# Decoder layer on one core: setup, self-attention and cross-attention parts in one block without barriers; odd key chunks as fp16 pairs; a new order in the second part

## The edit

The three blocks become one, and the barriers go. Weights are loaded into tensors where the fp16 parts overwrite the fp32 input chunk by chunk; the projection of batch 0 takes the chunks as they are split; Wo is bounded, scaled and split in rounds 0 and 1 of the attention; the maxima over partitions go through a TensorE transpose and a VectorE reduction instead of a GpSimd all-reduce. The tensors of the third part that are wanted first lie in the place of the attention's wqkv. The last two rounds of the attention are interleaved, by hand, with the first key and query steps of the third part. In the third part the odd key chunks are cut in high and low fp16 parts and multiplied in three fp16 products, and the steps of every engine stand in a new order.

Cut to its core:

```diff
-    with ctx:
-        ...
-        with ExitStack() as stage_ctx:
-            ...
-            block = stage_ctx.enter_context(nc.Block())
-        ...
-        block = ctx.enter_context(nc.Block())
+    shared["done"] = s_pte, s_qka, s_x1, s_x2lo
+    shared["attention"] = attention_sync, attention_gpsimd, attention_scalar, attention_vector, attention_tensor
...
+        block.sync(shared["attention"][0])
+        block.gpsimd(shared["attention"][1])
+        block.scalar(shared["attention"][2])
+        block.vector(shared["attention"][3])
+        block.tensor(shared["attention"][4])
...
+        def early():
+            sp.wait_ge(s_kv, batches)
+            sp.wait_ge(s_cst, 16 * (batches - 1))
+            sp.dma_start(shared["cx_all"], cx_dram[0, :, :]).then_inc(loaded["cx_loaded"], 16)
+            sp.wait_ge(s_x2st, 16)
+            sp.dma_start(shared["xn_all"], xn2_dram[0, :, :]).then_inc(loaded["xn_loaded"], 16)
...
+        def begin():
+            ...
+            for k in range(KC):
+                pe.wait_ge(s_wlo, k + 1)
+                for a, w in ((xnt_hi, wqkv_hi), (xnt_hi, wqkv_lo), (xnt_lo, wqkv_hi)):
+                    first, end = k == 0 and a is xnt_hi and w is wqkv_hi, k == KC - 1 and a is xnt_lo
+                    q0 = nc.tensor.matmul(acc[0][:, :], a[:, k, :], w[:, k, 0:BANK], start=first, stop=end)
+                    q1 = nc.tensor.matmul(acc[1][:, :], a[:, k, :], w[:, k, BANK:E], start=first, stop=end)
+                    kv = nc.tensor.matmul(scores[:, 0, :], a[:, k, :], w[:, k, E:NQKV], start=first, stop=end)
...
+        def output_low(k):
+            dve.wait_ge(s_wohi, k + 1)
+            nc.vector.scalar_tensor_tensor(wo_lo[:, k, :], in_o[k], wup[:, 1:2], wo_hi[:, k, :],
+                                           ALU.mult, ALU.subtract).then_inc(s_wolo, 1)
...
+            attend, output_projection = late["tensor"]
+            pe.wait_ge(s_pte, 8 * batches)
+            key_project(0, 0, True)
+            attend(batches - 1, 0)
+            attend(batches - 1, 1)
+            pe.wait_ge(s_qka, 2 * batches)
+            context_transpose(0, 0, True)
+            output_projection(batches - 1, 0, False)
+            key_project(0, 1, True)
+            output_projection(batches - 1, 1, False)
+            pe.wait_ge(s_x1, 2 * batches)
+            query_project(0, 0, True)
+            key_project(0, 2, True)
+            query_project(0, 1, True)
+            context_transpose(0, 1, True)
+            key_project(0, 3, True)
             walk(pe, run)
...
+            def key_low(b, s):
+                pool.wait_ge(S["kt_high"], 4 * b + s // 2 + 1)
+                nc.gpsimd.tensor_tensor(kxl[:, s // 2 % 2, :], kext[:, s % KRING, :], kxh[:, s // 2 % 2, :],
+                                        ALU.subtract).then_inc(S["kt_low"], 1)
...
+            def key_high(b, s):
+                act.wait_ge(S["kt_out"], 8 * b + s + 1)
                 if counts(8 * b + s + 1 - KRING):
                     act.wait_ge(S["a_full"], 8 * b + s + 1 - KRING)
+                nc.scalar.copy(kxh[:, s // 2 % 2, :], kext[:, s % KRING, :]).then_inc(S["kt_high"], 1)
...
-                pe.wait_ge(S["kt_out"], 8 * b + s + 1)
-                nc.tensor.matmul(ba[:, :], cxt[:, s, :], kext[:, s % KRING, :], start=(s == 0), stop=(s == NS - 1)).then_inc(S["a_full"], 1)
+                n = s // 2
+                if s % 2:
+                    pe.wait_ge(S["kt_high"], 4 * b + n + 1)
+                    nc.tensor.matmul(ba[:, :], cxt16[:, 0, n, :], kxh[:, n % 2, :], start=False, stop=False)
+                    nc.tensor.matmul(ba[:, :], cxt16[:, 1, n, :], kxh[:, n % 2, :], start=False, stop=False)
+                    pe.wait_ge(S["kt_low"], 4 * b + n + 1)
+                    nc.tensor.matmul(ba[:, :], cxt16[:, 0, n, :], kxl[:, n % 2, :], start=False, stop=(s == NS - 1)).then_inc(S["a_full"], 1)
+                else:
+                    pe.wait_ge(S["kt_out"], 8 * b + s + 1)
+                    nc.tensor.matmul(ba[:, :], cxt[:, n, :], kext[:, s % KRING, :], start=(s == 0), stop=False).then_inc(S["a_full"], 1)
```

More of the change, by code:

```diff
@@ new lines, in phase_attention @@
+    in_qkv = [wqkv[:, k + 2, :].bitcast(FP32) for k in range(KC)]
+    in_o = [wo[:, k + 2, :].bitcast(FP32) for k in range(KC)]
+    id32 = shared["id32"]
+    mask_sb = sb("mask_sb", [P, P])
+    cos_in = sb("cos_in", [P, DH])
+    sin_in = sb("sin_in", [P, DH])
+    cos_up = sb("cos_up", [P, DH])
+    sin_up = sb("sin_up", [P, DH])
+    wmax = sb("wmax", [P, 2])
+    wmax_all = sb("wmax_all", [P, 2])
+    wpow = sb("wpow", [P, 2])
+    wup = sb("wup", [P, 2])
+    scale_s = sb("scale_s", [P, 1])
@@ new lines, in phase_attention @@
+    xa = sb("xa", [P, E])
+    xn = sb("xn", [P, E])
+    xres = sb("xres", [P, E])
+    cx = sb("cx_in", [P, E])
+    cx_all = sb("cx_out", [P, CXW], FP16)
+    cdown = cx_all[:, 2 * E:2 * E + 2].bitcast(FP32)
+    kscale = cx_all[:, 2 * E + 2:CXW].bitcast(FP32)
+    cmax = sb("cmax", [P, 1])
+    call = sb("cmax_all", [P, 1])
+    cpow = sb("cpow", [P, 1])
+    cup = sb("cup", [P, 1])
+    x1 = shared["x1"]
+    stats = sb("stats", [P, 2, 6])
+    moments = sb("moments", [P, 2])
+    rstd = sb("rstd", [P, 1])
@@ new lines, in phase_attention @@
+    xn2 = sb("xn2", [P, E])
+    xn2_all = shared["xn2_all"]
+    stats2 = sb("stats2", [P, 2, 6])
+    mom2 = sb("mom2", [P, 2])
+    rstd2 = sb("rstd2", [P, 1])
+    at_hi = sb("at_hi", [P, KC, P], FP16)
+    at_lo = sb("at_lo", [P, KC, P], FP16)
+    pctx = ExitStack()
+    ctx.enter_context(pctx)
+    scores = pctx.enter_context(nc.psum_tensor("scores", [P, NJ, BANK], FP32))
+    acc = [pctx.enter_context(nc.psum_tensor(f"acc{n}", [P, BANK], FP32)) for n in range(4)]
+    s_xw = sem("x_weights")
@@ new lines, in phase_attention @@
+    s_vec = sem("x_vectors")
+    s_xmax = sem("wq_partition_max")
+    s_xspread = sem("wq_max_spread")
+    s_xpow = sem("wq_power_ready")
+    s_xwhi = sem("wq_high")
+    s_u = sem("u_full")
+    s_utaken = sem("u_taken")
+    s_w = [sem(f"weights_loaded{k}") for k in range(KC)]
+    s_wo_in = sem("output_weights_loaded")
+    s_tab = sem("tables_loaded")
+    s_chunk = sem("chunk_max_ready")
+    s_wmax = sem("partition_max")
+    s_wspread = sem("max_spread")
+    s_pow = sem("power_ready")
@@ new lines, in phase_attention @@
+    s_whi = sem("high_parts")
+    s_wlo = sem("low_parts")
+    s_osum = sem("output_weights_summed")
+    s_vord = sem("vector_order")
+    s_const = sem("half_ready")
+    s_wohi = sem("output_weights_high")
+    s_wolo = sem("output_weights_low")
+    s_xa = sem("x_loaded")
+    s_xres = sem("residual_loaded")
+    s_store = sem("x1_stored")
+    s_ord = sem("ln_order")
+    s_var = sem("variance_ready")
+    s_rstd = sem("rstd_ready")
+    s_ln = sem("rstd_scaled")
+    s_passed = sem("vector_passed")
@@ new lines, in phase_attention @@
+    s_passed_sp = sem("sync_passed")
+    s_xn = sem("xn_ready")
+    s_xhi = sem("xnt_high")
+    s_xlo = sem("xnt_low")
+    s_xnt = sem("xnt_full")
+    s_q = sem("q_full")
+    s_kv = sem("kv_full")
+    s_ropq = sem("q_rotated_halves")
+    s_ropk = sem("k_rotated_halves")
+    s_vnext = sem("v_next_ready")
+    s_v = sem("v_ready")
+    s_roped = sem("roped_ready")
+    s_qkt = sem("qkt_full")
+    s_qka = sem("qkt_out_scalar")
+    s_qkd = sem("qkt_out_vector")
+    s_s = sem("scores_full")
@@ new lines, in phase_attention @@
+    s_masked = sem("scores_taken")
+    s_max = sem("max_ready")
+    s_exp = sem("exp_done")
+    s_rsum = sem("rsum_ready")
+    s_norm = sem("prob_ready")
+    s_pt = sem("probt_full")
+    s_pte = sem("probt_ready")
+    s_av = sem("av_full")
+    s_ahi = sem("av_high")
+    s_alo = sem("av_low")
+    s_wo = sem("wo_full")
+    s_x1 = sem("x1_ready")
+    s_cx = sem("ctx_loaded")
+    s_spread = sem("ctx_max_spread")
+    s_cmax = sem("ctx_max")
+    s_call = sem("ctx_max_all")
+    s_cpow = sem("ctx_power")
@@ new lines, in phase_attention, with walk @@
+    s_cdown = sem("ctx_down")
+    s_cup = sem("ctx_up")
+    s_chi = sem("ctx_high")
+    s_clo = sem("ctx_low")
+    s_cst = sem("ctx_stored")
+    s_ord2 = sem("ln2_order")
+    s_var2 = sem("variance2_ready")
+    s_rstd2 = sem("rstd2_ready")
+    s_ln2 = sem("rstd2_scaled")
+    s_xn2 = sem("xn2_ready")
+    s_x2hi = sem("xn2_high")
+    s_x2lo = sem("xn2_low")
+    s_x2st = sem("xn2_stored")
+    loaded = shared["loaded"] = {n: sem("x_" + n) for n in ("cx_loaded", "xn_loaded")}
+    def walk(eng, run, begin, early=None):
+        begin()
+        run(0, True, True, False, False, False)
+        run(1, True, True, True, False, False)
+        run(2, True, True, True, True, False)
+        with eng.Fori(3, batches - 1) as i:
+            run(i, True, True, True, True, True)
+        run(batches - 1, False, True, True, True, True)
+        if early:
+            early()
+        run(batches, False, False, True, True, True)
```

(277 more changed lines are left out.)

1849 lines of the change are left out of this document (841 added, 1008 removed).

## What the kernel has to compute

```python
x = x + attention(layernorm(x), Wq, Wk, Wv, Wo)               # 32 query heads, 8 key heads, rope, causal softmax
x = x + cross(layernorm(x), ctx, ctx, Wq, Wk, Wv, Wo, bo, g)  # below
x = x + ffn(layernorm(x), ...)                                # 8-bit codes, silu(gate) * up, down

# cross: 8 heads of 64, the 128 positions are the channels, the 1,024 features the positions
qh = softmax(q, axis=head_dim) * SCALE
kh = softmax(k, axis=positions)
context = einsum('bhdn,bhen->bhde', kh, vh)
out = einsum('bhde,bhdn->bhen', context, qh)
out = Wo @ out + bo;  out = out / norm(out) * g * sqrt(128)
```

## Baseline

| | |
|---|---|
| median of 3 runs | 2678.09 us (2676.61 to 2682.95) |
| the profiled execution, its own time | 2678.79 us |
| its span | 2676.9 us |
| TensorE matmul busy | 2504.6 us (94%) |
| VectorE busy | 2188.6 us (82%) |
| ScalarE busy | 1725.0 us (64%) |
| GpSimd busy | 1097.7 us (41%) |
| mean granted TensorE clock | 0.985 |

### Profiler output for the unedited kernel

The page is one execution under the profiler, slowest core; times in us unless marked ns, Lnnn a source line. Parts: engine busy times, 40 slices in busy tenths (PEclk is TensorE's granted clock), DMA queues, the critical chain, the costliest instruction groups (busy, mean ns, idle before and its releaser), DMA issues.

```text
span 2676.9 us, 54775 instructions
## 1 busy us (share of the span) xinstructions
PE 2504.6 (94%) x16880; PEld 1513.1 (57%) x16880; DVE 2188.6 (82%) x4294; ACT 1725.0 (64%) x4759; POOL 1097.7 (41%) x907
## 2 busy tenths in 40 slices
PE   0899999999999999995799999999999999999995
PEld 0455555555555555552466666666666666666663
DVE  6877777777777777763599999999999999999995
ACT  2656666655666665553486777767777676777763
POOL 0334444444444444442144443444434444344442
PEclk9999999999999999997899999999999999999997
DMA  5222222222222222211411111111111111111110
GB/s 192 64 86 73 92 73 94 94 94 94 71 93 74 91 94 94 94 66 61 169 40 64 48 47 47 47 63 47 47 47 47 55 47 55 47 47 47 48 55 16
DMA packets 54258, 188.90 MB, mean 71 GB/s; under 512 B 6208, under 2 KB 7616, under 8 KB 54208
## 3 DMA queue, kind: packets, MB, share of 16 engines
q1 hardware_dynamic: 54208, 188.28, 20.4%
HBM read 121.11 MB, written 67.14 MB: 70 GB/s over the span
## 4 chain that ended last, share of the span: by engine, by line
PE 40%; DVE 5%; issue 5%; ACT 1%; POOL 1%; DMA 1%; DVEq 0%; ACTq 0%; POOLq 0%; SPq 0%
PE ba L1823 6%; PE bk L1862 4%; PE bt L1802 4%; PE bt L1813 3%; PE bk L1779 2%; PE bk L1781 2%; PE bk L1780 2%; PE bq L1765 2%; PE ba L1844 2%; PE bu L1844 2%; PE bq L1767 2%; PE bq L1766 2%; PE ba L1850 1%; DVE kneg L1505 1%; PE ba L1878 1%
## 5 line engine op out<-in xcount | busy, mean ns | idle before, releaser
L515 ACT ACTIVATE prob<-prob,negmax 128x128 f32<-128x128 f32 x1024 | 396.1, 389 | 230.4 <-DVE negmax L636 230.3
L463 POOL TENSOR_TENSOR prob<-prob,rsum 128x512 f32<-128x512 f32 x256 | 318.2, 1262 | 501.8 <-DVE rsum L640 501.8
L1227 POOL TENSOR_TENSOR qe<-qe,qinv 128x512 f32<-128x512 f32 x256 | 279.5, 1097 | 437.9 <-DVE qinv L1499 437.8
L1299 ACT COPY kext<-bt 128x512 f32<-128x512 f32 x256 | 151.3, 591 | 181.7 <-PE bt L1813 177.6
L523 ACT COPY probt<-scores 128x512 f32<-128x512 f32 x256 | 147.5, 590 | 184.7 <-PE scores L930 184.6
L1823 PE MATMUL ba<-kext,cxt 128*128 128x512 f32 x512 | 252.4, 595 | 0.0
L1862 PE MATMUL bk<-gm,qet 128*128 128x128 f32 x2048 | 239.2, 275 | 0.7 <-ACT qet L1310 0.7
L1862 PEld LDWEIGHTS bk<-gm,qet 128*128 128x128 f32 x2048 | 236.2, 192 | 5.4 <-ACT qet L1310 0.9
L1310 ACT COPY qet<-bt 128x512 f32<-128x512 f32 x256 | 148.7, 581 | 108.1 <-PE bt L1802 105.3
L1304 ACT ACTIVATE qe<-qe,x_scale_q 128x512 f32<-128x512 f32 x256 | 182.0, 723 | 52.0 <-DVE qe L1488 49.7
L1480 DVE TENSOR_REDUCE qmax<-bq 128x8 f32<-128x512 f32 x256 | 172.5, 684 | 31.6 <-PE bq L1767 30.7
(11 more groups left out here) (210 smaller groups left out, 6374.6 us busy)
## 6 DMA issues: line engine op xcount, KB each, us to landing
cx_dram<-cx_out SPq DMA_DIRECT2D x32, 513.0 KB, 6.6
cx_all<-cx_dram SPq DMA_DIRECT2D x32, 513.0 KB, 3.5
xa<-x SPq DMA_DIRECT2D x32, 512.0 KB, 3.8
cx_in<-ctx SPq DMA_DIRECT2D x32, 512.0 KB, 4.5
xres<-x SPq DMA_DIRECT2D x32, 512.0 KB, 4.5
x_dram<-x SPq DMA_DIRECT2D x32, 512.0 KB, 2.9
xn_dram<-xn_all SPq DMA_DIRECT2D x32, 512.0 KB, 2.9
x_xn<-xn_dram SPq DMA_DIRECT2D x32, 512.0 KB, 4.6
```

The lines of the kernel that those rows point to most:

```text
L463: nc.gpsimd.tensor_tensor(prob[:, k], prob[:, k], rsum[:, k].unsqueeze(2).to_broadcast([P, NG, P]), ALU.mult).then_inc(s_norm, 1)
L515: last = nc.scalar.activation(prob[:, k, g, :], prob[:, k, g, :], ACT.Exp, bias=negmax[:, k, g:g + 1], accum_out=psums[:, k, g:g + 1])
L1227: nc.gpsimd.tensor_tensor(e, e, qinv[:, r, :].unsqueeze(2).to_broadcast([P, XH, XD]), ALU.mult).then_inc(S["q_norm"], 1)
```

## Forecast, written ahead of the run

The prediction took TensorE as nearly full in the cross part (512.75 of 520 us), with VectorE's 39.0 us a batch capping the gain. Start, seam and cross batches: 2678 - 38 - 35 - 25 = 2580 us, range 2545 to 2620.

## Measured

New time over old: 0.9778, so faster.

| | before | after |
|---|---|---|
| median, runs on one chip | 2680.52 us (2676.61 to 2683.59, 4 runs) | 2621.54 us (2619.19 to 2622.54, 4 runs) |
| ratio, 95% interval | | 0.9778 (0.9763 to 0.9794) |
| span of the profiled execution | 2676.9 us | 2620.2 us |
| TensorE busy | 2504.6 us | 2480.1 us (95%) |
| VectorE busy | 2188.6 us | 2164.8 us (83%) |

The kernel became 59 us faster where I forecast 98, and its time lies just above the stated range.

A forecast was written before the change was run, and what follows sets the result against it.

The forecast's parts named there:

- the stated range: Whole kernel: predicted time between 2545 and 2620 us, around 2580 us.
- its slower case: Cross part: new order or longer path to fp16 product stalls TensorE 3.5 us a batch, near 2695 us; chance 0.03.

## Looking back

### Why the prediction was wrong

The direction was right and the size was not: 59 us measured, 98 forecast. The main causes of the measured gain are, in this order, the seam between attention and cross part (26 us), the new order of the cross part with its tiles' new places (21 us over 29 batches) and the earlier start (16 us); 6 us were lost again in the tail. Of the 41 us that the forecast was over, in the traces' spans, 22 lie in the start, 9 in the seam, 4 in the cross batches and 6 in the tail.

**The start, forecast 38 us, measured 16.** Two terms stood in it. The first projection was to end at about 50 us instead of 93, 43 us earlier. It ended 39.4 us earlier, and the first copy behind it began only 34.2 us earlier (61.0 us instead of 95.2), so this was over by 9. The prediction left out that the projection chunk by chunk finishes queries, keys and values together: VectorE's rotary steps, which had begun 6.6 us before the last product, now begin with it. The larger failed step is the second term: that Wo's split, moved into attention batches 0 and 1, would give back only 5 us, a size for which the prediction gave no row. With that work left out the kernel took 2605.8 us instead of 2621.5, and the steady attention batches began 16.9 us earlier; with Wo's load left out as well it took 2604.3 us, with the attention no earlier, so the load isn't the cause. The engines are not full there (VectorE 21.5 and ScalarE 19.5 of 25 us from 75 to 100 us), but each runs its steps in a fixed order, and Wo's eight bounds, eight high parts and eight low parts, of 1.05 to 1.3 us each (one took 2.1), stand in front of steps that TensorE's queue needs.

**The seam, forecast 35 us, measured 26.** That the fetch and the first steps of batch 0 leave the path was right. I let the product begin 5 us behind the attention's last normalisation. It began 14 us behind it: the last conversion of normalised rows starts at 1241.6 us and the first product at 1255.6, and between them lie the keys' exponential, their transposes and a cast of feed-forward weights of 2 us on ScalarE. With batch 0's steps in series behind the attention the kernel took 2634.2 us instead of 2621.5: about half of the gain is the filling of the drain. The other half stays without it, most likely the missing barrier and the early fetch, which no run separates.

**The cross batches, forecast 25 us, measured 21, for another reason.** The number looks good and the mechanism was wrong. I credited the fp16 pairs (one pass of 211 ns fewer in four chunks, 0.85 us a batch), and of the new order I said only that it might take something back. With all chunks in fp32 and the new order kept, a batch took 41.30 us against 41.32 with the pairs and 42.05 before, and the kernel 2617.9 us against 2621.5. So the order, with the tiles' new places, brought all of it and the pairs nothing. The traces show what may be behind the order's part: three VectorE steps that ran beside GpSimd products in the kernel before took 1523, 1416 and 965 ns there and take 804, 868 and 682 ns in the new order with all chunks in fp32. No run tested that alone. The passes are saved, since with GpSimd's subtractions left out a batch took 40.60 us and the kernel 2595.9 us. The step that failed is that GpSimd's four subtractions would cost nothing, since GpSimd had room. It has room (272.8 us busy of 520), but its running slows others: in the changed kernel two of VectorE's scaling steps take 1.53 and 1.16 us, and 0.80 and 0.49 us as soon as the subtractions are gone, and VectorE's busy time per batch falls from 38.4 to 37.2 us. With the subtractions running and TensorE waiting for none of them, a batch stayed at 41.31 us, and the trace shows no engine waiting for one, which excludes the wait for their result. My own sentence that VectorE's time caps the gain was the right concern, but I took its 39.0 us as given and did not ask what would lengthen it.

The page "SBUF — State Buffer" of the Trainium skill, section "SBUF: two separate sides", says that VectorE and GpSimd share one pair of ports, that it is an exclusive lock for a VectorE step in a two-port mode or with two inputs in SBUF (the latter only against a GpSimd instruction that reads SBUF), and that whoever comes second waits for the whole of the other's instruction. The trace agrees in the main: a subtraction ran from 1802.42 to 1803.51 us, and VectorE's step of otherwise 0.80 us, begun at 1802.53, ended at 1804.06, 0.55 us after it. A step that started whole behind the subtraction would have ended 0.25 us later still. In which mode the step ran no trace here shows.

Not settled is whether the lengthened VectorE steps alone hold the batch at 41.3 us, or also GpSimd's other steps, which come later behind 4.4 us of subtractions: no run moved the subtractions to another moment.

**The tail was not in the sum.** From the last product copy to the end the changed kernel needs 69.3 us, the one before 62.9. That the new order leaves more of a batch to later rounds, which would cost at the end alone, is my reading; no run tested it.

One sum of the prediction was off as well: its slower case adds up to 2692 us, not 2695. Nothing rests on it.

### What to carry to other kernels

Work moved out of a setup phase "into the gaps" of the first rounds of a pipeline is not free where engines run a fixed order: here 19 us of steps on ScalarE and 11 on VectorE cost 16 us of the kernel's time, so price such work by its own duration until a wait in those rounds shows otherwise. When a projection is reordered, look at which of its results now come later, and what had been running beside the rest. When an operation is given to GpSimd because it has room, look at which VectorE steps will run at the same moment, and place it beside those that don't slow down; a wait seen on TensorE, 0.9 us a batch here, can be removed without any gain. And when a change has two parts, a total that fits says nothing on which part made it.

### What the runs showed of the hardware

A subtraction on GpSimd (fp32 and fp16 in, fp16 out, 128x512, 1.09 us) that begins just ahead of a VectorE scaling step between tensors in SBUF lengthened that step from 804 to 1530 ns (128x1024, fp32 to bf16) and from 487 to 1158 ns (128x512, fp32), in the mean over 19 batches. A reduction of the keys on PSUM (128x1024) that ran beside a subtraction did not change: it took 1.23 us at 1800.54 us beside one that began at 1800.41, and 1.22 us in the mean with and without the subtractions. In the kernel before, a VectorE product of two tensors in SBUF (128x512, fp32) beside GpSimd products took 1416 ns, and 868 ns in the new order, where it meets less of them.
